# Constant multiplications put into TensorE's waits in a fused two-layer Flamingo block

**Profile.** How to read it: one execution, slowest core, us unless ns; L and a number is a source line. 1 busy time by engine, 2 the same in 40 slices (tenths; PEclk the granted TensorE clock), 3 DMA queues, 4 the chain that set the end, 5 groups by cost and what they waited for, 6 DMA issues and landing times.

```text
span 346.9 us, 8909 instructions
## 1 busy us (share of the span) xinstructions
PE 292.2 (84%) x2998; PEld 223.8 (65%) x2998; DVE 233.5 (67%) x715; ACT 153.5 (44%) x422; POOL 200.4 (58%) x355
## 2 busy tenths in 40 slices
PE   3997799987969876888799999968997888996774
PEld 3674577765747665876577877736775666765553
DVE  0562679998888786666644546777859688584384
ACT  3533255543325223244455555543663645643341
POOL 8308845635475683477300027775687898994291
PEclk9999599999889688566999999985999999999699
DMA  4790697000000011111223325320000010000003
GB/s 117 203 288 4 272 421 332 2 2 2 3 30 17 17 40 39 57 53 54 59 79 85 86 84 133 90 62 23 18 19 15 17 33 2 3 3 2 0 24 99
DMA packets 27193, 25.06 MB, mean 72 GB/s; under 512 B 5316, under 2 KB 25485, under 8 KB 26637
## 3 DMA queue, kind: packets, MB, share of 16 engines
q1 hardware_dynamic: 25101, 20.28, 18.1%
q0 software_dynamic: 2048, 4.20, 4.1%
HBM read 9.92 MB, written 14.55 MB: 71 GB/s over the span
## 4 chain that ended last, share of the span: by engine, by line
PE 45%; DVE 21%; POOL 11%; ACT 6%; issue 6%; DMA 1%; SPq 0%; DVEq 0%; POOLq 0%; ACTq 0%
PE bank L294 6%; PE bank L282 6%; PE scores_ps L309 6%; DVE mx L431 5%; PE scores_ps L1446 5%; DVE pr L471 4%; PE bank L1428 3%; PE bank L1429 3%; PE bank L1430 3%; POOL back L1530 2%; PE bank L1437 2%; POOL rstd L108 2%; DVE xrn L1043 2%; POOL kbd L212 1%; PE bank L276 1%
## 5 line engine op out<-in xcount | busy, mean ns | idle before, releaser
L379 ACT ACTIVATE pT<-bank 128x512 f32<-128x512 f32 (+1 forms) x96 | 47.6, 529 | 51.5 <-PE bank L282 51.3
L1530 POOL DMA_INDIRECT back<-expert_rows,row_of x32 | 31.3, 977 | 46.4 <-DMA expert_rows<-w_sb 37.8
L431 DVE TENSOR_REDUCE mx<-scores_ps 128x8 f32<-128x616 f32 x64 | 47.8, 788 | 10.0 <-PE scores_ps L309 10.0
L282 PE MATMUL bank<-ident,pr 128*128 128x128 f32 x320 | 51.8, 301 | 2.3 <-DVE pr L471 2.3
L471 DVE TENSOR_TENSOR pr<-scores_ps,mx 128x512 f32<-128x512 f32 (+1 forms) x96 | 49.6, 573 | 0.6
L282 PEld LDWEIGHTS bank<-ident,pr 128*128 128x128 f32 x320 | 41.4, 156 | 11.2 <-issue 8.7
L309 PE MATMUL scores_ps<-kbd,work 32*128 32x308 f32 x256 | 34.9, 540 | 8.8 <-DVE pr L471 7.9
L294 PE MATMUL bank<-pT,vbd 128*32 128x128 f32 x768 | 40.4, 284 | 0.0
L294 PE MATMUL bank<-pT,ones_bd 128*32 128x128 f32 x768 | 39.2, 277 | 0.0
L914 POOL DMA_INDIRECT expert_rows<-xrn,row_of x32 | 31.7, 990 | 8.0 <-issue 7.8
L254 POOL TENSOR_TENSOR xs<-xs,tmp 128x128 f32<-128x128 f32 x32 | 14.6, 456 | 36.1 <-ACT tmp L396 31.6
(11 more groups left out here) (240 smaller groups left out, 623.5 us busy)
## 6 DMA issues: line engine op xcount, KB each, us to landing
expert_rows<-back SPq DMA_DIRECT2D x4, 2048.0 KB, 14.1
w_sb<-expert_rows SPq DMA_DIRECT2D x39, 64.0 KB, 1.7
expert_rows<-w_sb SPq DMA_DIRECT2D x39, 64.0 KB, 1.8
w_sb<-in_L_ffn_w_dram SPq DMA_DIRECT2D x4, 512.0 KB, 5.9
xs<-in_x_dram SPq DMA_DIRECT2D x4, 256.0 KB, 3.6
w_sb<-in_L_ffn_w_dram SPq DMA_DIRECT2D x4, 256.0 KB, 6.7
out_dram<-xs SPq DMA_DIRECT2D x3, 256.0 KB, 2.3
expert_rows<-xrn,row_of POOLq DMA_INDIRECT x32, 2.2
```

Source lines behind the costliest of these rows:

```text
L282: mm = pe.transpose(ps[:, P * i:P * i + P], pr[:, u, P * c:P * c + P], ident[:])
L379: act.activation(pT[:, lo:lo + P * len(chunks)], ps[:, 0:P * len(chunks)], ACT.Exp, scale=SCALE).then_inc(pT_ready, 1)
L431: dve.tensor_reduce(max_parts(v)[1 + half], sc[:, RG // 2 * half:RG // 2 * half + RG // 2], AX.X, ALU.max).then_inc(max_ready, 1)
L1530: pool.indirect_dma_start(back[:, b, k, :], None, xrow, bass.IndirectOffsetOnAxis(ap=row_of[:, b, k:k + 1], axis=0)).then_inc(gathered[b % ...
```

**Timings so far.**

| what | value |
|---|---|
| time, median of 3 runs | 346.5 us (346.13 to 349.79) |
| profiled execution, its own time | 348.58 us |
| its span, from the first to the last instruction | 346.9 us |
| mean granted clock of TensorE over the span | 0.907 |
| instructions in the trace | 8909 |

**Task.**

```python
x = x + tanh(g_xattn[0]) * xattn0(layernorm(x), ctx_768, wq, bq, wk, bk, wv, bv, wo, bo)
x = x + tanh(g_ffn[0])   * experts(layernorm(x), w1, w2, router_w)      # silu(gate) * up, top 2 of 8
x = x + tanh(g_xattn[1]) * xattn1(layernorm(x), ctx_768, mask, Wq, Wkv)  # softmax over 77 columns
x = x + tanh(g_ffn[1])   * mix(layernorm(x), W_r, W_k, W_v, mu_r, mu_k)  # sigmoid(r) * (relu(k)^2 @ W_v)
```

**Modification.** A helper, `keep_busy`, multiplies the identity (as weights) with the first three tiles' keys in `kT` (231 columns, written in setup and never after) n times, into the first 231 columns of a bank whose contents are no longer needed or are overwritten before they are read. Its results are read by nobody. Calls stand at 24 places in PE's list: at the start of chosen slots of both attentions (the dictionary `FILLS`, by slot), around the first query of each layer, after setup, in `last_quarter`, before the first and after the last block of the experts, and in the channel mixing. In all, 63 such products are added: 24 + 16 in slots, 4 around the queries, 4 after setup, 7 in `last_quarter`, 2 and 3 around the experts, 3 in the mixing. Two waits of PE are added, for `k_copied` after setup and for `packed_ready` in `last_quarter`, which make sure that the bank's old contents have been read. The lists of the other engines are the same.

```diff
+        FILL = 3 * S2
+
+        def keep_busy(pe, ps, n):
+
+            for _ in range(n):
+                pe.matmul(ps[:, 0:FILL], ident[:], kT[:, 0, 0:3, :], start=True, stop=True)
...
+            FILLS = ({1: 2, 8: 2, 10: 3, 12: 6, 14: 3, 16: 4, 17: 4} if layer == 0 else
+                     {1: 2, 6: 4, 9: 3, 12: 2, 14: 1, 17: 4})
...
                 def body(g, u, t):
+
+                    keep_busy(pe, bank[3], FILLS.get(t, 0))
                     if stage(t, 0):
                         pe.wait_ge(q_ready, t + 1)
...
                 before(pe)
                 transpose_in(0)
+                keep_busy(pe, bank[3], 1)
                 query(0)
+                keep_busy(pe, bank[3], 1)
                 slots(pe, body, lambda t: after(pe, t))
...
+                    pe.wait_ge(k_copied, 6)
+                    keep_busy(pe, pbank(7), 4)
...
                 def last_quarter(pe, turn):
                     turn(pe, (4, 5))
+                    pe.wait_ge(packed_ready, 1)
+                    keep_busy(pe, pbank(6), 3)
                     Tensor.transpose_rows(pe, NQ - 1)
                     turn(pe, (6, 7))
                     Tensor.logits(pe, NQ - 1)
                     turn(pe, (8, 9))
+                    keep_busy(pe, pbank(6), 2)
                     Tensor.positions(pe, NQ - 1)
                     turn(pe, (10, 11))
+                    keep_busy(pe, pbank(6), 2)
...
                     if s == -1:
                         Tensor.count(pe, 1)
+                        keep_busy(pe, pbank(6), 2)
...
                 slots(((0, inner), (2, transpose_in), (-2, outer), (-1, transpose_y)), between)
+                keep_busy(pe, pbank(7), 3)
...
                     Tensor.transpose_in(pe, 1)
+                    keep_busy(pe, pbank(0), 3)
                     Tensor.values(pe, 0)
```

**Estimate beforehand.** PE was taken to bound the kernel at half clock after its waits. Stretch gains summed to 17.7 us, less 1.0 margin gave 16.5; 348.58 - 16.5 = 332 us, forecast 327 to 337, full range 327 to 340.

**Outcome.** The edit saved 3.0% of the run time.

The changed kernel took 336.73 us (median of 4 runs, 334.62 to 339.08), against 347.72 for the kernel before (4 runs, 346.13 to 349.79). The ratio is 0.9701, with a 95% interval of 0.9645 to 0.9758: 3.0% faster. The profiled execution took 334.62 us, the lowest of its four.

The account below looks back on a forecast made before the run.

Parts of the forecast that it names:

- What bounds the kernel; the price of half clock.: In ten stretches, about 65 us, PE bounds at half clock; a tile's scores cost 0.61 us more, ten transposes 1.31.
- One added product is 0.385 us.: Each added product, two instructions, takes PE 0.385 us at full clock, 0.77 at half; all 63 take 24.3 us.
- The added products cost nothing.: At full clock they need about two thirds of PE's waits, so cost nothing; after setup 0.2 us was allowed.
- second rival: Slower: added products run at half clock, do not raise it and outlast their waits; 358 us, chance 0.05.
- 139 to 163, 0.8 + 3.9: Last quarter and experts' first blocks: 0.8 us from weight transposes, then 3.9, lowered from 4.3 for POOL's last scatter.
- the load of the second-half blocks waits for POOL's scatter: Expected sign in the experts: that load cannot start before POOL's last scatter lands at 166.9, so at most 4.2 us.
- A margin of 1.0 for short falls, since rows alike went either way.: Taken off the summed gain: 1.0 us for 0.2 at setup and one or two short clock falls that may remain.
- Starts of layer 1, 3.3: Slots 0 and 1 of layer 1, 231 to 241 us: full clock gives 3.3 us, from 2.8 to 3.4.
- first rival: Part of it only: the clock still falls in some filled places or DVE and POOL eat the gain; 340 us, chance 0.12.
- The base: The gain was subtracted from the profiled execution, 348.58 us, without taking off the 2.1 us to the three runs' median.
- third rival: Transposes do not count, multiplications do: 139 to 163 stays at half clock; about 339 us, chance 0.04.
- The fourth, no change: What PE gains is lost in other waits, within 1% of before; 346 us, chance 0.05.

Follow-up runs that it names:

- e2: Changed kernel with each added product 8 columns wide instead of 231, at the same places: 348.4 us, ratio 1.0108 to the kernel before.
- e4: Changed kernel with twice as many added products at every place (126): 343.5 and 344.8 us, against 337.02 for the unaltered change on that chip.
- e11: Changed kernel without the three added products ahead of the last quarter's rows, their wait kept: 334.37 us.
- e7: Changed kernel with six added products instead of four in slot 17 and two new ones in slot 18 of layer 0: 335.47 us.
- e5: Changed kernel with the five transfers that clear the experts' rows spread over slots 0 to 7 of layer 0: 335.71 us.
- e8: Changed kernel without the ten added products in slots 6, 9, 12 and 14 of layer 1: 337.93 us.
- e9: Changed kernel with the alterations of e5 and e7 together: 334.18 us, ratio 0.9685 to the kernel before.
- e1: Changed kernel unaltered, run again for a second trace: 337.02 us, ratio 0.9799 to the kernel before.
- e10: Changed kernel unaltered, in five rounds beside e9 on the same chip: 336.55 us, ratio 0.974 to the kernel before.
- e6: Changed kernel with only 15 of the 63 added products, around the two starts and after the experts' last block; wait in `last_quarter` removed: 342.02 us.
- e3: Changed kernel with each added product replaced by four transposes of 128 columns: 336.5 us, ratio 0.9815 to the kernel before.

**Why the prediction came out as it did.**

The forecast of 332 us was 4.7 low, just inside its 327 to 337: 2.5 of it because the profiles differ by 14.0 us and not by 16.5, and 2.1 because the profiled run was the fastest of its four. The mechanism holds. The sizes, by the prediction's steps:

- **What bounds the kernel; the price of half clock.** Right. Scores and ten transposes in the chain are at their short times (0.73; 0.44 + 0.38 + 0.33 and the like), and e2 ties the gain to the length of the products in the waits. One reading was too strong: at the start of layer 1, show DVE busy for 7.98 of 10.20 us, not much less than PE's 8.58. Six of the nine stretches of the table gave within 0.4 us of their terms.
- **One added product is 0.385 us.** Right: 0.39 in the chain. The sign "126 instructions of some 24 us" read 22.2 + 8.5 = 30.7, because busy time counts at each of 24 places the tail of the last product (six instructions take 1.37 us in the chain, 0.21 more than 3 x 0.385), and six ran at half clock.
- **The added products cost nothing.** Right at full clock, and nearly at the limit: e4. Wrong ahead of the last quarter's rows, where the clock was low when PE came to them. That is the second rival's mechanism, at its stated condition, at one place: e11.
- **139 to 163, 0.8 + 3.9.** This term was too large: 3.1 came. The second part came as I had added it up for PE, 4.3, and the cap by which I lowered it to 3.9 was wrong. The 2.2 of the earlier trace rows count from the issue, so the scatter issued at 163.72 landed at 165.95, not at 166.9, and the cap would have been 5.2. Nor does it bind: in the trace after, the last scatter had landed at 159.20, and SP issued the load at 161.44, after a store for which it waited until 160.27 for DVE; in e7 the three are 159.38, 160.15 and 158.99. So the sign "the load of the second-half blocks waits for POOL's scatter" did not come; PE's own blocks, with the ACT and DVE work between them, set that load. The first part, 0.8, came out as -1.2, since the clock fell again just ahead of it. I had counted each filled wait as closed. Slot 17 has 1.2 of its 2.7 left; e7 fills it, and adds two products in slot 18, and the dip goes.
- **"A margin of 1.0 for short falls, since rows alike went either way."** Wrong in kind for the one that matters: this fall stands in all three traces of the unaltered change, and in e5, e8 and e11, and it is gone in e7 and e9. That four products take only 1.5 of 2.7 could have been read from the lengths. Right for the others: 321 in e1, 166.6 in e10, and layer 1 in e6 against e8.
- **Slot 3.** Not foreseen: 1.4 us, which go when the clears are spread (e5); that it is late instructions is likely, not shown. The prediction asked what each added product takes on PE, and not what 252 more instructions (the trace counts 9161 for 8909) do to their own loading.
- **Starts of layer 1, 3.3.** 2.7 came: the first query there was at full clock already, which is 0.3 of the difference; the rest is open.
- **The ends of the sum.** The bullets' low and high ends add up to 13.4 and 21.8, not to 12.8 and 20.9 ("0.8 each, from 0.6 to 1.9" was not doubled in full). The range would hardly move: 326.8 for its lower end, and 339.6 for the first rival.
- **The base.** The profiles differ by 348.58 - 334.62 = 14.0 us, the medians by 347.72 - 336.73 = 11.0. I did not take off the 2.1 by which the profiled run of before lay above the median then known, because runs should differ less once the waits are filled. They still spread over 4.5 us, 334.62 to 339.08, at clocks from 0.985 to 0.989. The profiles ended as they did by the choice of run: that of before is 0.9 above its median, that of after 2.1 below.

So 17.7 became 17.7 - 1.4 (slot 3) - 1.6 (139 to 163) - 0.6 (layer 1) - 0.4 + 0.3 (small ones) = 14.0 between the two spans. Between the medians it is 11.0; the other 3.0 are the choice of runs.

The third rival, that transposes don't count, is refuted by e3. The fourth, no change, lies outside all intervals of the unaltered change. The first, part of the gain only, was the nearest in kind: one filled place still falls. What makes runs of the same kernel differ by 4 us is known in part: the clock (e1 and e10), the setup (the scores of tile 0 start at 34.46, 34.15 and 35.45 in the three traces of the unaltered change), and perhaps what the last section shows of DVE, though none of these three traces has it. The spread of the first four runs is not explained.

**What to carry to other kernels.**

Where a matrix engine stands at a lower clock after its waits, work that nobody reads can pay for itself: 252 added instructions of 8 columns gain nothing, and with 24 us of products in waits the kernel gains 2.0 to 3.0%. Size each place by its own wait: fill all of it, since a wait that is half filled may let the clock fall and the filler then costs double, and no more than it, since the excess is on the path. After adding instructions, look for stops in which the engine waits for nothing, and try whether they go when large transfers that run at that time are spread.

**What the runs showed of the hardware.**

- PE can stand for 1.0 us because of transfers that it does not wait for: with 8.85 MB of clears issued within 3.1 us (median 14.2 us to landing) slot 3 takes 5.92 us; with the same clears spread (median 6.8) it takes 4.49 (e5).
- PE's float32 transposes held the granted clock at a mean of 0.984 to 0.995 (e3), as products did (0.979 to 0.995 in e1).
- DVE can be held up beside POOL. In e7 one instruction of DVE in the mixing took 1557 ns while an addition of POOL (1.26 us) that started within 0.02 us of it ran beside it; the others of its form take 472 to 485. The group in e7 by form (duration ns min, median, max), then in the trace after:

```profile
L1830 DVE SCALAR_TENSOR_TENSOR vc<-vc,mus x10: 472/750/1557, 306.2 to 325.7; 128x512 f32<-128x512 f32 x6, 128x256 f32<-128x256 f32 x4
```

```profile
L1830 DVE SCALAR_TENSOR_TENSOR vc<-vc,mus x10: 479/747/823, 306.5 to 324.9; 128x512 f32<-128x512 f32 x6, 128x256 f32<-128x256 f32 x4
```

The same stands in e4 (1561 ns) and e5 (1559), each time beside an addition of POOL that starts within 0.02 us; in the other ten traces no instruction of this form takes over 486. In these three, the last values come about 8.45 us after the keys of the mixing's third group, and 7.25 in before and in the trace after. In e7, DVE also starts this work later there, so the 1.2 us are not all shown to be this one instruction's, and what the two engines compete for was not tried.
